# A fused attention and expert kernel: the preparation's V stores issued by GpSimd instead of SyncE

**Profile.** How to read it: one execution, slowest core, us unless ns; L and a number is a source line. 1 busy time by engine, 2 the same in 40 slices (tenths; PEclk the granted TensorE clock), 3 DMA queues, 4 the chain that set the end, 5 groups by cost and what they waited for, 6 DMA issues and landing times. The chain is left out here.

```text
span 1940.1 us, 27648 instructions
## 1 busy us (share of the span) xinstructions
PE 1739.8 (90%) x9014; PEld 1512.6 (78%) x9014; DVE 1152.2 (59%) x1761; ACT 862.8 (44%) x1393; POOL 789.2 (41%) x535
## 2 busy tenths in 40 slices
PE   7759999699989999966858999999869998999995
PEld 5547877599978999954637888888769997899995
DVE  2269996335428888843546555555433542888884
ACT  1233331223217999951233232323122322799994
POOL 0033432200245888840006353535220034688884
PEclk9979999799989999987989999999989999999998
DMA  8965541677873444438862313130067787244443
GB/s 273 298 216 172 190 166 66 211 269 251 253 261 68 80 77 80 85 44 287 245 191 89 121 38 124 37 115 27 22 224 265 249 260 253 66 77 81 84 78 44
DMA packets 196036, 292.76 MB, mean 151 GB/s; under 512 B 34978, under 2 KB 86818, under 8 KB 193570
## 3 DMA queue, kind: packets, MB, share of 16 engines
q1 hardware_dynamic: 125762, 200.81, 31.4%
q0 software_dynamic: 16480, 37.37, 10.6%
q10 hardware_dynamic: 53664, 52.97, 8.8%
HBM read 176.16 MB, written 115.45 MB: 150 GB/s over the span
## 5 line engine op out<-in xcount | busy, mean ns | idle before, releaser
L1701 POOL TENSOR_TENSOR m_gu_lo<-m_w_gu,m_gu_hi 128x704 fp32r<-128x704 f32 x164 | 286.9, 1750 | 345.2 <-ACT m_gu_hi L1432 344.8
L97 PE MATMUL m_gu_ps<-m_gu_hi,m_xT 128*128 128x352 f32 (+1 forms) x1136 | 382.4, 337 | 6.7 <-POOL m_gu_lo L1701 6.7
L98 PE MATMUL m_gu_ps<-m_gu_lo,m_xT 128*128 128x352 f32 (+1 forms) x1136 | 370.4, 326 | 0.0
L99 PE MATMUL m_gu_ps<-m_gu_hi,m_xT_lo 128*128 128x352 f32 (+1 forms) x1136 | 370.1, 326 | 0.0
L1432 ACT ACTIVATE m_gu_hi<-m_w_gu 128x704 fp32r (+1 forms) x328 | 259.0, 791 | 27.5 <-PE m_gu_ps L99 21.3
L1527 DVE TENSOR_TENSOR m_gu_lo<-m_w_gu,m_gu_hi 128x704 fp32r<-128x704 f32 x164 | 195.5, 1193 | 62.4 <-ACT m_gu_hi L1432 61.8
L97 PEld LDWEIGHTS m_gu_ps<-m_gu_hi,m_xT 128*128 128x128 f32 x1136 | 216.8, 191 | 13.0 <-issue 7.4
L98 PEld LDWEIGHTS m_gu_ps<-m_gu_lo,m_xT 128*128 128x128 f32 x1136 | 217.0, 191 | 5.5
L99 PEld LDWEIGHTS m_gu_ps<-m_gu_hi,m_xT_lo 128*128 128x128 f32 x1136 | 216.3, 190 | 0.0
L97 PE MATMUL m_y_ps<-m_d_hi,m_hT 128*128 128x512 f32 x426 | 168.9, 397 | 10.7 <-DVE m_hT_lo L1545 10.7
L98 PE MATMUL m_y_ps<-m_d_lo,m_hT 128*128 128x512 f32 x426 | 167.7, 394 | 0.0
(11 more groups left out here) (182 smaller groups left out, 3476.7 us busy)
## 6 DMA issues: line engine op xcount, KB each, us to landing
m_w_gu<-in_gu SPq DMA_DIRECT2D x18, 1408.0 KB, 7.6
m_src<-sorted_rows ACTq DMA_DIRECT2D x78, 256.0 KB, 3.5
v<-p_v_st SPq DMA_DIRECT2D x64, 256.0 KB, 4.2
a<-p_a_st ACTq DMA_DIRECT2D x64, 256.0 KB, 5.3
a_raw<-a SPq DMA_DIRECT2D x32, 512.0 KB, 6.3
v_raw<-v SPq DMA_DIRECT2D x32, 512.0 KB, 7.9
m_res<-x SPq DMA_DIRECT2D x64, 256.0 KB, 4.4
m_src<-xn ACTq DMA_DIRECT2D x60, 256.0 KB, 5.1
```

The lines of the kernel that those rows point to most:

```text
L97: pe.matmul(out, hi_w, hi_x, start=start, stop=False)
L98: pe.matmul(out, hi_w, lo_x, start=False, stop=False)
L99: return pe.matmul(out, lo_w, hi_x, start=False, stop=stop)
L1701: pool.tensor_tensor(gu_lo[:, c, :, 0:F], raw_gu(e, c), gu_hi[:, c, :, 0:F].bitcast(F32), ALU.subtract).then_inc(s_gulo[0], 1)
```

**Timings so far.**

| | us |
|---|---|
| median of 3 runs | 1937.68 |
| lowest, highest | 1937.2, 1940.07 |
| the profiled execution, its own time | 1941.79 |
| its span in the trace | 1940.1 |
| TensorE matmul busy in the span | 1739.8 (90%) |
| VectorE, ScalarE, GpSimd busy | 1152.2, 862.8, 789.2 |

**Computes.**

```python
def cross_attention(x, ctx, Wq, Wk, Wv, Wo):      # 16 heads of 128
    q, k, v = heads(x @ Wq), heads(ctx @ Wk), heads(ctx @ Wv)
    p = softmax(q @ k.T / sqrt(128))              # 512 x 64 for each batch and head
    return concat(p @ v) @ Wo
x = x + cross_attention(layernorm(x), ...)        # layer 1 also has an RMS norm on q and k
x = x + experts(layernorm(x), ...)                # 8 experts, top 2, and a shared one
```

**Modification.** The 32 stores of V in each preparation are issued by GpSimd, through its queue, under the same condition (the copies of two heads are done) and with the same semaphores. SyncE's program keeps the loads. The credit that SyncE gave to the stores' semaphores at the start is left out, and VectorE's wait for a free staging tile counts without it.

```diff
         @block.sync
...
-            for par in range(2):
-                sp.sem_inc(s_vstored[par], STORES)
...
                 if last >= 3:
                     sp.wait_ge(s_vproj, g + 2)
                     load_kv(g + 3, 1 - par)
-                for half in range(2):
-                    heads = slice(half * HG // 2, (half + 1) * HG // 2)
-                    sp.wait_ge(s_vcopy, HG * g + heads.stop + 1)
-                    for b in range(B):
-                        sp.dma_start(v_d[b, bass.ds(g * HG + heads.start, HG // 2)].rearrange("h s n -> s h n"),
-                                     v_st[(b % 2) * S:(b % 2 + 1) * S, par, b // 2, heads]).then_inc(
-                                         s_vstored[par], 16)
                 if last >= 2:
                     sp.wait_ge(s_aunit, HG * (g + 1))
                     sp.wait_ge(s_vunit, HG * (g + 1))
                     load_qo(g + 2, par)
             groups(sp, step)
-            for par in range(2):
-                sp.wait_ge(s_vstored[par], STORES * (NG // 2 + 1))
...
         @block.vector
...
-                dve.wait_ge(s_vstored[par], STORES * (i + 1))
+                after(dve, s_vstored[par], STORES * i)
                 v_copies(g, par, range(2))
...
         @block.gpsimd
...
+            def step(g, par, i, last):
+                for half in range(2):
+                    heads = slice(half * HG // 2, (half + 1) * HG // 2)
+                    pool.wait_ge(s_vcopy, HG * g + heads.stop + 1)
+                    for b in range(B):
+                        pool.dma_start(v_d[b, bass.ds(g * HG + heads.start, HG // 2)].rearrange("h s n -> s h n"),
+                                     v_st[(b % 2) * S:(b % 2 + 1) * S, par, b // 2, heads]).then_inc(
+                                         s_vstored[par], 16)
+            groups(pool, step)
+            for par in range(2):
+                pool.wait_ge(s_vstored[par], STORES * (NG // 2))
```

**Predicted.** The prediction took the preparation's chain TensorE, ScalarE, TensorE as the bound, with ScalarE's A issues delaying its copies. It counted 2 us won in each of two preparations: 1937.7 - 2 x 2 = 1934 us, range 1926 to 1942.

**Outcome.** Run time stayed within half a per cent, up by 0.48%.

The changed kernel took 1949.68 us, the median of 8 runs (1944.03 to 1956.18); the kernel before, run beside it, 1940.03 us (8 runs). The ratio is 1.0048, with a 95% interval of 1.0028 to 1.0068: slower by about 9.3 us.

The account below looks back on a forecast made before the run.

Parts of the forecast that it names:

- The path from ScalarE's issues to TensorE: In the preparation TensorE waits for ScalarE's copies of A while ScalarE issues stores; 8.8 us of waits in the first.
- The step that failed: Preparation: ScalarE's issue time can be won if SyncE's simultaneous issuing lengthens it; 1.65 us in the worst half.
- the 3.63 us that the prediction took as undisturbed: Four A issues by ScalarE in one half, supposed free of disturbance, set against 5.28 us in the half before.
- most of the lengthening may be theirs: DMA engines stay as full as before and may cause most of ScalarE's longer issues, so only 2 us per preparation counted.
- the second preparation as equal to the first: The gain of 2 us counted in the first preparation was taken to hold for the second too.
- the term of -2 us in each: Gain counted in each of the two preparations from shorter ScalarE issues: 2 us, taken twice.
- The assumption under it: Preparation's V stores moved to GpSimd: the bytes stay the same and the DMA engines stay as full as before.
- The end of the stage: First preparation's end, at 102 us, should hold: GpSimd's last V stores land near 100.3, before A's.
- the 4.9 us that the prediction took from indirect stores: Landing time of a GpSimd indirect DMA, used to put the landing of V's last four stores near 100.3 us.
- The strongest way to the other side: GpSimd needs about 2 us an issue, falls behind, holds the barrier some 4 us longer per preparation: 1946; slower overall 0.17.

**Why the prediction was wrong.**

The forecast was 1934 us, a gain of about 4, with a range of 1926 to 1942; measured were 1949.68 us against 1940.03 for the kernel before, a ratio of 1.0048 (1.0028 to 1.0068), about 9.3 us slower.

**The main cause.** The stores of A that ScalarE issues take longer beside V's stores from GpSimd's queue than beside the same stores from SyncE's, and ScalarE copied nothing for TensorE while it issued (behind four issues of 6.42 us, from 946.58 us on, its next copy began at 953.04). Over both preparations the issues of A grew from 78.7 us (37.1 + 41.6) to 92.2 (42.2 + 50.0) and TensorE's waits for ScalarE's copies from 14.9 us (8.8 + 6.1) to 19.6 (11.5 + 8.1). In the first preparation these waits (2.7 us more) are nearly the whole loss of 2.8 us. In the second, 5.5 us longer, the waits grew by 2.0, a dip of TensorE's granted clock behind one of them (0.54 for 3.7 us) cost 1.7, and the last four A issues took 5.80 us instead of 3.79. In both kernels A's stores end the stage: the next one begins 3.7 to 4.0 us after the last A issue.

**A second cost that did not show.** V's last stores, issued by GpSimd, themselves end later. With all A stores removed, each preparation was 3.1 and 3.2 us longer with V from GpSimd than with V from SyncE (kernel 1932.66 us against 1926.91), all of it after the issue of the last four V stores. In the changed kernel A's stores end later still and cover it.

**What was right.** The path from ScalarE's issues to TensorE is real: with A issued by SyncE instead, TensorE's waits for ScalarE fell from 11.5 to 0.7 us in the first preparation, and the second gave back 4.1 of its 5.5 us. (The first got no shorter, as a load of weights then came late by 7.5 us, and the kernel took 1.0025 of the time before.) GpSimd's issue was no danger either: 0.60 us a store.

**The step that failed** is the one that gave the gain: "what can be won is ScalarE's issue time, if it is lengthened by SyncE issuing at the same time". Taking SyncE's issuing away did not shorten it. With V's stores gone four issues take 2.65 to 3.2 us (4.6 to 5.1 behind weight loads), with V from SyncE 3.6 to 6.6, with V from GpSimd 3.3 to 8.5; so the 3.63 us that the prediction took as undisturbed was not. What lengthens A's issue is V's traffic, whoever issues it: the 16 DMA engines are busy 95% of the first preparation's main stretch with V from SyncE, 94% with V from GpSimd and about 66% without V. The prediction had this in one clause ("most of the lengthening may be theirs") and put only the size of the gain down to it, not its sign. It also took the second preparation as equal to the first: the term of -2 us in each came out as +2.8 and +5.5.

**The assumption under it** was that the same bytes cost the same on another queue. They did not: in a half without weight loads the packets of V's megabyte took 4.57 us of the engines from GpSimd and 4.17 from SyncE, and four A issues beside them 6.39 us instead of 5.53. The Trainium skill ("DMA: Bandwidth & Descriptors", "Issuing engines are not separate DMA queues") says that DMAs from scalar, sync and gpsimd run on the same 16 engines and interleave, and that another issuing engine saves only the sequencer's time. The trace agrees: no time was won. The Trainium skill ("DMA: Bandwidth & Descriptors", "Issuing engine by pattern") calls the hardware path generally faster; the ratio of 1.0048 agrees.

**The end of the stage** was to hold, with V's last stores landed before A's. It held in that A's stores still ended last, but with less room than thought: the 4.9 us that the prediction took from indirect stores as the time to land was short. Without A, 9.89 us passed from the issue of GpSimd's last four stores to the next stage, 6.83 from SyncE's; with 9.89 us, by estimate, V would have let the first preparation of the changed kernel end at 104.0 us, and A ended it at 105.1. With V issued behind A, or with no A, GpSimd's last store did end it.

**The strongest way to the other side** came near the measured time (1946) by luck: it wanted GpSimd to fall behind with its issues, at 2 us each, and to hold the barrier. GpSimd took 0.60 us and A's stores held it.

**Ruled out by runs:** the weight loads, which start earlier in the changed kernel and lengthen two A issues of the second preparation (7.86 and 8.46 us): held back, those fell to 5.26 and 5.77, and that preparation still took 93.15 us against 93.71. The size of V's packets: with the same 4 KB packets from SyncE's queue the kernel took 0.9974 of the time before. Another order of V and A as a cure: with V issued behind A the issues fell to 2.96 and 3.81 us in the last two halves of the first preparation, but the next stage began 10.5 us after ScalarE's last issue instead of 3.7, and the kernel stayed at 1.0038.

**Open:** why A's issues take longer when V comes through GpSimd's queue, and what fills the time between GpSimd's last packet and the end of the stage (3.5 us without A). No run here separates what GpSimd's queue does with a store from the pace at which GpSimd issues (four stores in 2.38 us, whether or not the engines are full; SyncE's took 2.96 to 4.76).

**What to carry to other kernels.**

Before a DMA is moved to another queue, look at the busy share of the DMA engines in that stage: at 95% here a slow issue got no faster by taking another engine's issues away, and much faster (2.65 us instead of 5.53) by taking the traffic away. Plain stores that end a stage, or that share the engines with others whose issuer is on the critical path, were better left on SyncE's queue here, even though GpSimd was idle. What did shorten the kernel was fewer stores at that time: 16 us without V's, 17 without A's, which also spares ScalarE the issues (V from SyncE).

**What the runs showed of the hardware that was not expected.**

- A plain store of 64 partitions x 2 rows of 2 KB went out as 80 packets from GpSimd's queue and as 144 from SyncE's; with 4 KB runs SyncE's queue made 80 too.
- With no A stores, the stage went on for over 3.5 us without any DMA packet after the last of GpSimd's stores; with SyncE's, data still moved less than 1.7 us before the end.
- GpSimd issued a plain store of 256 KB in 0.60 us, faster than its indirect ones (0.98 us); SyncE took 0.60 to 2.67 us for the same store.
